# Expert units at the ends of two graph layers: four different PSUM banks, and an issue order ahead of the last variances and of the root rows

**Profiler page.** One profiled execution on the slowest core, in us unless ns is written; L12 is line 12 of the kernel. 1 busy time (PEld: TensorE's weight loads), 2 busy tenths in 40 slices (PEclk: granted clock), 3 DMA queues, 4 the chain that ended last, 5 costly groups with the idle time before them and its releaser, 6 DMA issues.

```text
span 4304.0 us, 61949 instructions
## 1 busy us (share of the span) xinstructions
PE 3816.6 (89%) x22762; PEld 1767.0 (41%) x22762; DVE 3451.0 (80%) x6559; ACT 2351.6 (55%) x3833; POOL 1507.9 (35%) x1513
## 2 busy tenths in 40 slices
PE   4888889898988989889898989989899898988988
PEld 2232344334434344353433434343354343434345
DVE  3878878788787888878788787888878788787872
ACT  2545556465655646556465665646556455664643
POOL 2624315252342524315243341624315243242410
PEclk8898999999999999999999999999999999999999
DMA  2000000000000000000000000000000000000000
GB/s 96 1 4 1 1 6 1 4 3 2 5 1 4 3 4 3 1 6 1 4 3 2 5 1 4 3 4 3 1 6 1 4 3 2 5 1 4 4 2 6
DMA packets 22816, 22.97 MB, mean 5 GB/s; under 512 B 3378, under 2 KB 21818, under 8 KB 22122
## 3 DMA queue, kind: packets, MB, share of 16 engines
q1 hardware_dynamic: 22506, 18.93, 1.4%
HBM read 14.72 MB, written 4.19 MB: 4 GB/s over the span
## 4 chain that ended last, share of the span: by engine, by line
PE 46%; DVE 35%; ACT 10%; issue 7%; POOL 1%; DVEq 0%; SPq 0%; DMA 0%; ACTq 0%; POOLq 0%
DVE R L2099 8%; PE bank L906 7%; PE bank L1043 6%; PE bank L1052 5%; PE bank L768 4%; DVE X L2106 4%; PE bank L840 3%; ACT X L1413 2%; DVE X L2138 2%; DVE R L1831 2%; PE bank L780 2%; PE bank L923 2%; PE bank L909 2%; PE bank L829 2%; DVE R L2073 2%
## 5 line engine op out<-in xcount | busy, mean ns | idle before, releaser
L580 POOL TENSOR_TENSOR X<-X,R 128x512 f32<-128x512 f32 (+1 forms) x624 | 787.4, 1262 | 819.8 <-DVE X L2106 815.8
L2099 DVE TENSOR_TENSOR R<-bank,R 128x1024 f32<-128x1024 f32 (+1 forms) x624 | 738.8, 1184 | 74.5 <-PE bank L923 2.1
L2138 DVE TENSOR_TENSOR X<-X,bank 128x1024 f32<-128x1024 f32 (+2 forms) x432 | 484.7, 1138 | 250.6 <-PE bank L808 125.1
L1413 ACT ACTIVATE X<-X,c_vec 128x1024 f32<-128x1024 f32 (+2 forms) x432 | 498.2, 1173 | 218.3 <-DVE X L2138 215.2
L1043 PE MATMUL bank<-XT,c_w 128*128 128x512 f32 x1024 | 524.1, 627 | 15.4 <-DVE Ho L2281 7.8
L1052 PEld LDWEIGHTS bank<-c_w,SQ 128*128 128x128 f32 x4096 | 489.2, 192 | 90.8 <-issue 84.0
L1052 PE MATMUL bank<-c_w,SQ 128*128 128x128 f32 x4096 | 513.0, 278 | 0.0
L906 PE MATMUL bank<-R,c_W 64*128 64x512 f32 (+1 forms) x832 | 464.7, 639 | 34.1 <-ACT R L1456 18.8
L2106 DVE SCALAR_TENSOR_TENSOR X<-bank,bgc,R 128x512 f32<-128x512 f32 (+1 forms) x624 | 455.9, 731 | 28.4 <-PE bank L960 6.2
L1539 ACT ACTIVATE SQ<-bank,c_vec 128x512 f32<-128x512 f32 x512 | 346.4, 686 | 225.6 <-PE bank L1043 175.2
L944 PE MATMUL bank<-X,WR 64*128 64x512 f32 (+1 forms) x832 | 463.7, 638 | 2.8 <-DVE Ho L2281 2.8
(11 more groups left out here) (288 smaller groups left out, 6250.0 us busy)
## 6 DMA issues: line engine op xcount, KB each, us to landing
c_w<-in_w SPq DMA_DIRECT2D x2, 2048.0 KB
out<-Ho SPq DMA_DIRECT2D x32, 128.0 KB, 1.9
c_fpW<-in_fpW SPq DMA_DIRECT2D x1, 3200.0 KB
X<-in_x SPq DMA_DIRECT2D x34, 75.0 KB, 2.0
X<-in_txt SPq DMA_DIRECT2D x32, 64.0 KB, 1.9
X<-in_sel SPq DMA_DIRECT2D x1, 600.0 KB
X<-in_sel SPq DMA_DIRECT2D x1, 300.0 KB
X<-in_raw SPq DMA_DIRECT2D x1, 256.0 KB
```

Source lines behind the costliest of these rows:

```text
L580: TT(dst, dst, TQ[:, k % 3, 0:cols], ALU.subtract).then_inc(zs_ok, 1)
L1413: A_(dst, dst, ACT.Gelu, bias=v(f"b{l}"), scale=v(f"g{l}")).then_inc(x_ok, 1)
L2099: TT(TQ[:, k % 3:4:3 - k % 3, 0:cols], bR[k % 2][:, :, 0:cols], both, ALU.mult).then_inc(t_ok, 1)
L2138: TT(dst, dst, b, ALU.mult).then_inc(u_ok, 1)
```

**Old kernel.**

- median of 3 runs: 4304.7 us (4301.35 to 4305.9)
- the profiled execution's own time: 4305.8 us
- its span in the profile: 4304.0 us
- PE busy: 3816.6 us (89%)
- DVE busy: 3451.0 us (80%)
- ACT busy: 2351.6 us (55%)
- POOL busy: 1507.9 us (35%)
- granted clock of TensorE, mean: 0.974 of full speed
- one turn of the loop: about 259 us (layer 2's first root instruction at 1059.82 and at 1319.18 us)

**Reference program.**

```
def reference(x, txt, ...):
    h = tok_ref(x)                      # 3 graph layers, each:
                                        #   h = attention over (j-1, j, j+1) of x @ W, plus bias
                                        #   x = gelu(layer_norm(h + x @ R) * g + b)
                                        # then a projection and a layer norm
    h = concatenate([h, txt], axis=1)
    h = h + attn_ref(layernorm(h))
    h = h + ffn_ref(layernorm(h))
    return h

def ffn_ref(x):
    p = softmax(x @ router_w.T); weights, indices = top_k(p, 2)
    hidden = gelu(x @ w1[e].T + b1[e])          # 128 -> 512, for all 8 experts e
    outputs = hidden @ w2[e].T + b2[e]          # 512 -> 128
    return sum of the two chosen outputs, weighted
```

**Modification.** It gives the four units of expert 0 the banks 0, 2, 1, 6 and those of expert 4 the banks 0, 6, 7, 1, and drops the waits that the shared bank needed. In layer 2, units 1 and 2 are issued before the last two variance batches; in layer 1, unit 1 stays between the last two batches and unit 2 comes right behind the last one. Unit 3 follows the transposed variances. `down` of units 0, 1 and 2 now stands before `rstd_rows`, `down` of unit 3 behind it; the piece of `down` that stood between the second and third spread is gone from there. On ACT, the Gelu of unit 0 comes behind the last square. In `experts(t)` the wait for expert 3's addition goes between the units of expert 4.

```diff
--- before.py
+++ after.py
@@ -310,7 +310,7 @@
         def hidden_bank(e, m):
 
             if e in (0, 4):
-                return bank[(0, 2, 1, 2)[m]]
+                return bank[((0, 2, 1, 6) if e == 0 else (0, 6, 7, 1))[m]]
             return bank[{1: (0, 4), 3: (3, 4), 5: (6, 7)}.get(e, (1, 2))[m % 2]]
 
         def alpha_bank(l, k):
@@ -1014,12 +1014,18 @@
                 if tail:
                     pe.wait_ge(d_sb, s * AGG + T0[l] - NT0 + NT[l])
                     up(s - 1, e, (0,))
+                    if l == 2:
+                        pe.wait_ge(t_ok, s * AGG + T0[l] - NT0 + NT[l])
+                        up(s - 1, e, (1, 2))
                 variance(s, l, BATCHES[l] - 2)
-                if tail:
-                    pe.wait_ge(t_ok, s * AGG + T0[l] - NT0 + NT[l] + 1)
+                if tail and l == 1:
+                    pe.wait_ge(t_ok, s * AGG + T0[l] - NT0 + NT[l])
                     up(s - 1, e, (1,))
                 variance(s, l, BATCHES[l] - 1)
                 if tail:
+                    if l == 1:
+                        up(s - 1, e, (2,))
+                    pe.wait_ge(t_ok, s * AGG + T0[l] - NT0 + NT[l] + 1)
                     pe.wait_ge(hid_sb, (s - 1) * E * MT + e * MT + 2)
 
             def token_columns(t, b):
@@ -1038,7 +1044,7 @@
 
                 for m in units:
                     k = e * MT + m
-                    if m >= 2 or e == 7:
+                    if m >= 2 and e not in (0, 4) or e == 7:
                         pe.wait_ge(hid_sb, t * E * MT + k)
                     mm(hidden_bank(e, m), w1[:, k * P:k * P + P], XT2[:], start=True, stop=True).then_inc(hid_ps, 1)
 
@@ -1207,10 +1213,13 @@
                         gate_rows(t)
                     if e == 1:
                         added(t, 0)
-                    up(t, e)
+                    up(t, e, (0, 1))
+                    if e == 4:
+                        added(t, e - 1)
+                    up(t, e, (2, 3))
                     if e == 2:
                         expert_bias(t)
-                    if e > 1:
+                    if e > 1 and e != 4:
                         added(t, e - 1)
                     down(t, e)
 
@@ -1219,18 +1228,15 @@
                 graph_layer(s, 1, tail, moe)
                 variance_rows(s, 1)
                 if tail:
-                    up(t, 0, (2, 3))
-                    down(t, 0, (0,))
+                    up(t, 0, (3,))
+                    down(t, 0, (0, 1, 2))
                 else:
                     keep_warm(18, bank[3])
                 rstd_rows(s, 1)
                 if tail:
-                    down(t, 0, (1, 2))
-                    hidden_done(t, 0)
+                    down(t, 0, (3,))
                 pe.wait_ge(rp_ok, s * 3 + 2)
                 for m in range(PAIRS[1] + 2):
-                    if m == 2 and tail:
-                        down(t, 0, (3,))
                     if m < PAIRS[1]:
                         spread_rstd(s, 1, m)
                     if tail and m == 3:
@@ -1264,19 +1270,16 @@
                 graph_layer(s, 2, tail, moe)
                 variance_rows(s, 2)
                 if tail:
-                    up(t, 4, (2, 3))
-                    down(t, 4, (0, 1))
+                    up(t, 4, (3,))
+                    down(t, 4, (0, 1, 2))
                 else:
                     keep_warm(18, bank[3])
                 rstd_rows(s, 2)
                 if tail:
-                    down(t, 4, (2,))
-                    hidden_done(t, 4)
+                    down(t, 4, (3,))
                 pe.wait_ge(rp_ok, s * 3 + 3)
                 for m in range(PAIRS[2] + 2):
                     if m == 2:
-                        if tail:
-                            down(t, 4, (3,))
                         keep_warm(2, bank[4])
                     if m == 3:
                         keep_warm(1, bank[0])
@@ -1493,10 +1496,10 @@
                         mean_columns(s, l)
                     if l == 1 and n in (1, 2) and tail:
                         attention_norm(s - 1, n - 1)
+                    if n >= 3:
+                        square(s, l, n - 3)
                     if n == NT[l] + 2 and moe:
                         hidden(s - 1, 0 if l == 1 else 4, (0,))
-                    if n >= 3:
-                        square(s, l, n - 3)
                     if l == 1 and n == 6 and tail:
                         token_columns(s - 1)
                     if l == 1 and n == 11 and tail:
```

**Estimate beforehand.** No engine was taken as the bound; stages follow one another, each worth its last wait. Layer 2's 26.8, layer 1's 11.9 and the end's 1.2 sum to 39.9 us off the 4304.7 median: 4265 us, range 4251 to 4287.

**Outcome.** The edit saved 0.89% of the run time.

The changed kernel takes 4267.6 us (median of 4 runs, 4266.1 to 4268.9) beside 4305.3 for the kernel before (4 runs, 4301.4 to 4306.5): a ratio of 0.9911, 95% interval 0.9899 to 0.9923. It is faster by 0.9%; the forecast was 4265 and the range 4251 to 4287. The profiled execution took 4267.6 us, its span is 4265.8 us, 38.2 shorter than that of before, and the mean granted clock is 0.978 (0.974 before).

What follows compares the result with a forecast made beforehand.

Steps and rivals of the forecast that it cites:

- Layer 2, 26.8 us: End of layer 2: DVE's wait for the transposes goes in fourteen turns, 24.5 us, and shrinks 2.3 in the last.
- the 24 matmuls fit: Before the root rows, both layers: unit 3 and 24 `down` matmuls take 3.8 us of 4.1, 0.3 to spare.
- Layer 1, 11.9 us: End of layer 1: eight matmuls fewer behind the root rows make the first spread 0.79 us earlier, in 15 turns.
- the 0.1 for unit 2: End of layer 1: unit 2 ahead of the transposes makes them 0 to 0.3 us late; 0.1 was taken.
- The end, 1.2 us: Last step's own experts: units 2 and 3 of expert 0 no longer wait 1.26 us for a Gelu; 1.2 us, once.
- What was moved at no cost: Layer 1, between second and third spread: removing `down` there wins and costs nothing, since DVE is normalising the first pair.
- Rival (a): Both layers: the emptier stretch drops the clock 10 to 20 times, 1.7 us each; 4282 to 4299, chance 0.10.
- the signs of being wrong: PE reaching the root rows after DVE, layer 1's transposes 0.5 later, or the clock dropping behind the first spreads.
- I keep eight: Window: clock falls stay at eight of fourteen turns, 1.7 us each at most; none would give -13.6 us, fourteen +10.2.
- (b): Both layers, every turn: the clock falls 30 times at 1.7 us, 51 us against 39.9, so 4316; chance 0.03.
- (c): Layer 1 gives nothing: unit 2 costs a full unit or the 24 matmuls overrun the roots; 4277, chance 0.10.
- (d): Nothing shows: the shorter ends are waited for again further on, by POOL's or ACT's queue; 4300, chance 0.05.

Runs made afterwards that it cites:

- filled in layer 1: The changed kernel plus five matmuls whose result nobody reads between the spreads of layer 1: 4259.0 us, ratio 0.9894.
- `down` of unit 3 back: The changed kernel with `down` of unit 3 put back between the second and third spread of layer 1: 4259.7 us, ratio 0.9895.
- layer 2 alone: The kernel before with only the edits for layer 2 and for expert 4 among the last step's own experts: 4273.3 us, ratio 0.9925.
- layer 1 alone: The kernel before with only the edits for the end of layer 1, expert 0's banks included: 4287.2 us, ratio 0.9956.

**Why the prediction was right.**

**Layer 2, 26.8 us: right by its mechanism and its size.** Alone it gave 27.07 from layer 1 to 2. The wait is gone in all fourteen turns (0.03 us between two instructions, where 0.06 was put), and the last turn's wait shrank by 2.43 (6.32 to 3.89), where 2.3 was put. PE's arrival came out nearly as worked out: by the same 0.67 us from the transposes, DVE could have begun at 1314.08 (1313.41 + 0.67), 0.31 ahead of the end of its coordinates at 1314.39, where the prediction's terms make 0.22 (1316.97 against 1317.19). DVE's coordinates were what came next, as predicted, and the 24 matmuls fit with 0.92 to spare, where 0.3 was put. The runs with the two halves taken back show that both were needed: without the place of the units the whole gain goes, without the order on ACT 17.5 us. The new banks are the condition of that order and win next to nothing by themselves: with them, waits of 0.78 and a first spread at 6.17 us came back as soon as the order was taken back.

**Layer 1, 11.9 us: right mechanism, the term was too small.** The first spread came 0.90 earlier in each turn, the upper bound, not 0.79: the 0.1 for unit 2 was not needed, since the transposes still end before DVE leaves the router (its first root instruction has no idle time in brackets). With no fall at either place both layers give 39.1 (filled in layer 1, 1566.53 - 1527.39) to 40.5 us (`down` of unit 3 back, 1566.53 - 1526.01), where 26.8 + 11.9 = 38.7 were put.

**The end, 1.2 us: right mechanism, a little too small.** Timeline of PE at the last step's expert 0, after; then the same with layer 2 alone, which keeps the wait.

```profile
4198.21 3.70 PE L1049 MATMUL bank<-XT,c_w 128*128 128x512 f32 x8 [0.51 <-DVE router L2241]
```

```profile
4204.03 1.98 PE L1047 MATMUL bank<-XT,c_w 128*128 128x512 f32 x4 [1.26 <-ACT SQ L1545]
```

The four units run in one piece, and from expert 0's first unit to expert 1's it is 8.66 us after, 10.18 before: 1.52 less. Expert 4 is 0.24 shorter (7.01 against 7.25). The rest of the 3.07 us by which the end is shorter in the whole change lies ahead of expert 0 (0.66) and behind the start of expert 7 (0.64), where the clock is granted at half for 10.2 us instead of 13.7 and for 2.8 instead of 4.6. The 1.18 of layer 2 alone is not this term: expert 0 takes 10.18 us there too.

**What was moved at no cost: here a step failed.** "so nothing waits for PE, and nothing is won" is true of the waits, but the `down` that left the stretch between the second and third spread had kept PE busy there, and the clock fell in 11 turns. Rival (a) named this place, the number (10 to 20) and the price at 1.7 us; it had 0.10. It did happen, mostly at 1.23 us each, 14.9 us in all by the table (1542.30 - 1527.39, against the kernel filled in layer 1). That the clock might drop behind the first spreads also stands among the signs of being wrong, and by that sign the prediction was wrong here. The eight matmuls that left the place are worth 16.3 us there (1542.30 - 1526.01, `down` of unit 3 back).

**"I keep eight": the step that made up for it.** The window fell in two turns, not eight. From layer 2 to 1 there are 12.0 us less. Of these, 1.5 come from the 0.11 between turns without a fall (152.88 us before, 152.77 after), most of it the router's hand-over to the roots (0.16 us from start to start, 0.25 before); the other 10.4 are what turns take above that, in the main the turns with a fall. In the kernel before a fall cost 1.5 to 2.1 there, where 1.7 at most was put. So that 4265 came so close to 4267.6 was luck: two errors on the clock, of 14.9 and some 10.4 us, had opposite signs; the waits alone were forecast well. With no fall left in the window the stretches are 14.9 us shorter, 13.3 without the 1.5, where the prediction put 13.6. Why the window falls less often after this change is not settled: it has the same work in both kernels, and the number is two to eight from kernel to kernel, until the stretch is filled. Each number is of one execution, so how much of it is the kernel's and how much the execution's is not shown.

**The other rivals.** (b), the same fall in every turn of both layers, did not come: layer 2's stretch stays at 1.00 because the units that fill it stand there. The Trainium skill, page "TensorE: Matmul & The Clock Gate", section "A second HAM failure mode: psum-queue depth-cycling", tells of a kernel whose PE idles briefly and often between groups of matmuls while it cycles through banks, and whose clock goes back and forth for it. The trace agrees for the stretch in layer 1 in 11 turns of 15, where PE has gaps of 0.95 and 0.52 us between its spreads, and five matmuls in the gaps ended it; that a turn as empty kept its clock (1.85 of 3.50 us busy), that section does not explain. (c) is ruled out by the first spread at 5.27, (d) by the table, in which the shorter stretches are not waited for again.

**What to carry to other kernels.**

Work that waits for nothing still has two places: one where it is off the path, and one where it keeps PE from standing idle. Taken off the path from behind the root rows it paid 0.90 us a turn; taken out of the gaps between the spreads it lost 1.23 in most turns, though nobody waited for it there. Put waiting work first into the longest idle stretch ahead of a wait, here 2.62 us worth 27 us over the kernel, then look at the granted clock of every stretch that the work was taken out of, and leave useful work in it, or fill it with unread matmuls if there is none: here the one gave 4259.7 us and the other 4259.0. Parts of such a change do not add up (32.3 + 18.4 against 37.7), so count the falls in each run before two runs are compared.

**What was not expected of the hardware.**

- The clock's fall moves. With the same work in the window it fell in 8 turns before, 2 after, 7 with layer 2 alone, 5 with layer 1 alone, counted in one execution of each. In the changed kernel it fell behind layer 1's first spreads in eight turns in a row, then not in three turns, with PE as empty in both.
- A fall costs unlike amounts by what it hits: nothing that shows late in the window (152.88 us with it and without), 1.23 us behind layer 1's spreads, 1.1 to 1.5 us more wait at the end of layer 2, and 1.44 more (5.50 against 4.06) where it hits the 24 matmuls that the roots are to cover.
- A hand-over from PE to ACT and back covers eight matmuls: from the start of the root rows to the spread it is 1.20 us with nothing between, of which ACT works 0.59, and with eight matmuls between the spread comes no later (5.27 us behind the roots against 5.26).
